# Expert up weights copied on chip by VectorE, and eight expert numbers read in one load on TensorE

## The diff under test

The transfers of up weights go from SyncE's and ScalarE's queues. VectorE copies the up weights of the next body's tiles instead, into the same buffers, between its other copies of a body; it reads the eight expert numbers of that body in one go. TensorE also reads the eight numbers at the start of a body, where it read one ahead of each second product.

```diff
+    def body_experts(eng, i):
+        _, values = nc.values_load_multi_w_load_instructions(s.te[0:1, bass.ds(BT * i, BT)], engines=[eng.engine],
+                                                             min_val=0, max_val=E - 1)
+        return values
...
         @block.sync
-                    for t in range(TB * r, TB * r + TB):
-                        if layer == 0 and t % 2 and not start:
-                            continue
-
-                        wait_apart(sp, hid_ready, BT * i + (t + 1))
-                        e = expert(sp, i, t)
-                        sp.dma_start(wst[t][:, :], W1[:, bass.ds(e, 1), :].rearrange("p e f -> p (e f)"))\
-                          .then_inc(w_load[t], 16)
...
         @block.scalar
-                    if layer == 0 and t % 2 and more:
-
-                        e = expert(act, i + 1, t)
-                        act.dma_start(wst[t][:, :], W1[:, bass.ds(e, 1), :].rearrange("p e f -> p (e f)")).then_inc(w_load[t], 16)
-
-            for start, end in ((0, GB[0] - 1), (GB[0] - 1, BODIES - 1)):
-                if layer == 0 and start:
-
-                    act.wait_ge(s.placed, NG)
-                with act.Fori(start, end) as i:
-                    warm(act, s, i + (BODIES + B - 2 if layer else 1), ACT.Gelu)
-                    body(i, True)
-            body(BODIES - 1, False)
+
+            with act.Fori(0, BODIES - 1) as i:
+                warm(act, s, i + (BODIES + B - 2 if layer else 1), ACT.Gelu)
+                body(i)
+            body(BODIES - 1)
...
         @block.vector
+            def weights(i, t, e, again=True):
+
+                if again:
+                    dve.wait_ge(hid_ready, BT * i + (t + 1))
+                dve.tensor_copy(wst[t][:, :], W1[:, bass.ds(e, 1), :].rearrange("p e f -> p (e f)")).then_inc(w_ready, 1)
+
             def body(i, more):
+                if more:
+                    of_tile = body_experts(dve, i + 1)
+                    for t in range(TB):
+                        weights(i + 1, t, of_tile[t])
                 outputs(i, 0)
                 if more:
                     turned(i + 1, 0)
+                    for t in range(TB, BT - 2):
+                        weights(i + 1, t, of_tile[t])
                     turned(i + 1, 1)
+                    for t in range(BT - 2, BT):
+                        weights(i + 1, t, of_tile[t])
                 outputs(i, 1)
 
+            def first_weights():
+                for t, e in enumerate(body_experts(dve, 0)):
+                    weights(0, t, e, again=False)
+
+            if layer == 1:
+                dve.wait_ge(s.w1_in, 32)
+            first_weights()
...
         @block.tensor
             def first(i, t):
                 r = t // TB
-                pe.wait_ge(w_load[t], 16 * i + (loaded + 16))
+                pe.wait_ge(w_ready, BT * i + (t + 1))
...
-            def second(i, t):
+            def second(i, t, e):
                 r = t // TB
-                e = expert(pe, i, t)
                 pe.wait_ge(gelu_done, BT * i + (t + 1 + RING))
...
             def body(i, more):
 
+                of_tile = body_experts(pe, i)
                 for t in range(BT):
...
-                    second(i, t)
+                    second(i, t, of_tile[t])
```

More of the change, by code:

```diff
@@ L942, in experts @@
     sums = s.sums = Sums(sem, layer)
-    x_load, w_load, loaded = s.x_load, s.w_load, 16 * BODIES * layer
+    x_load, loaded, w_ready = s.x_load, 16 * BODIES * layer, sem("w_ready" + tag)
     (x_turned, xT_ready, hid_ready, gelu_done, y_ready, yb_ready) = (
@@ L971, in _, with loads @@
         def _(sp):
-            def loads(g, n, start=False):
+            def loads(g, n):
                 i = n + BODY0[g]
@@ L998, in _ @@
                 sp.wait_ge(scattered[g], 16 * 2 * TB * GROUPS[g] * (layer + 1))
-                loads(g, 0, start=g == 0)
+                loads(g, 0)
                 if g > 0:
@@ L1047, in _, with body @@
                 warm(act, s, 0, ACT.Gelu)
-            def body(i, more):
+            def body(i):
                 for t in range(BT):
@@ L1841, in build @@
         s.zeroed, s.w0_in, s.w1_in = sem("slots_zeroed"), sem("w0_in"), sem("w1_in")
-        s.x_load, s.w_load = [sem(f"x_load{r}") for r in range(2)], [sem(f"w_load{t}") for t in range(2 * TB)]
+        s.x_load = [sem(f"x_load{r}") for r in range(2)]
         s.stats_sems = [sem(f"stats_{n}") for n in ("st", "mv", "std", "done")]
```

## What the kernel has to compute

```python
# layer 0: 4096 tokens, hidden size 256
topv, topi = jax.lax.top_k(tokens @ router_w.T, 2)
w = softmax(topv)
gate = zeros((T, 8)).at[arange(T)[:, None], topi].add(w)
for e in range(8):
    out += gate[:, e:e + 1] * (gelu(tokens @ w1[e].T) @ w2[e].T)

# layer 1: hidden size 512, two experts and one shared
up = einsum('th,ehi->tei', xf, up_w) + up_b
eo = einsum('tei,eih->teh', gelu(up), down_w) + down_b
combined = einsum('teh,te->th', eo * 0.1, w)
shared = (gelu(xf @ sw_up + sb_up) @ sw_down + sb_down) * 0.1
out = shared + combined
```

## Where the time went without the edit

| what | us |
| --- | --- |
| median of 3 runs | 1029.23 |
| lowest and highest | 1028.68, 1032.94 |
| the profiled execution, its own time | 1029.1 |
| its span in the trace | 1027.3 |
| TensorE busy in the span | 829.8 (81%) |
| VectorE busy | 550.0 (54%) |
| ScalarE busy | 477.6 (46%) |
| GpSimd busy | 413.0 (40%) |

### Profiler output for the unedited kernel

The page is one execution under the profiler, slowest core; times in us unless marked ns, Lnnn a source line. Parts: engine busy times, 40 slices in busy tenths (PEclk is TensorE's granted clock), DMA queues, the critical chain, the costliest instruction groups (busy, mean ns, idle before and its releaser), DMA issues. The chain is left out here.

```text
span 1027.3 us, 20497 instructions
## 1 busy us (share of the span) xinstructions
PE 829.8 (81%) x5585; PEld 608.0 (59%) x5586; DVE 550.0 (54%) x1205; ACT 477.6 (46%) x999; POOL 413.0 (40%) x520
## 2 busy tenths in 40 slices
PE   2698828467844998999999999995729999999994
PEld 1476627356732455556556565553706999899763
DVE  4378624111553898777777777763661111134265
ACT  1465622112211356676776766674312455555420
POOL 1554826727014861323333332221147740700374
PEclk9899959879985899999999999998559999999998
DMA  4930126447513422121321212100003666765222
GB/s 129 339 112 1 42 85 201 144 136 204 175 58 114 139 81 77 47 92 31 105 63 61 98 40 93 43 6 1 1 25 102 224 227 204 238 207 200 78 69 64
DMA packets 102078, 111.94 MB, mean 109 GB/s; under 512 B 12369, under 2 KB 70415, under 8 KB 102031
## 3 DMA queue, kind: packets, MB, share of 16 engines
q1 hardware_dynamic: 88654, 89.85, 27.2%
q0 software_dynamic: 8192, 16.79, 5.8%
q10 hardware_dynamic: 5184, 4.72, 1.4%
HBM read 41.06 MB, written 38.80 MB: 78 GB/s over the span
## 5 line engine op out<-in xcount | busy, mean ns | idle before, releaser
L1563 ACT ACTIVATE Pb<-ps,low 128x512 f32<-128x512 f32 x320 | 216.3, 688 | 133.5 <-PE ps L1662 89.1
L891 POOL DMA_INDIRECT YG<-yslots,slot x128 | 125.7, 982 | 151.0 <-DMA yslots<-yb 113.2
L1441 DVE TENSOR_REDUCE m<-ps 128x4 f32<-128x1024 f32 x128 | 156.0, 1220 | 53.1 <-PE ps L1639 35.3
L1662 PE MATMUL ps<-Q,KZ 128*128 128x128 f32 (+3 forms) x512 | 173.1, 400 | 4.7 <-ACT Pb L1563 4.0
L377 POOL DMA_INDIRECT xslots<-XN,slot x128 | 123.4, 964 | 86.4 <-DVE slot L368 46.4
L1365 POOL TENSOR_SCALAR_AFFINE_SELECT Pb<-Pb 128x512 f32<-128x512 f32 (+1 forms) x84 | 67.6, 804 | 192.4 <-ACT Pb L1563 191.7
L1662 PEld LDWEIGHTS ps<-Q,KZ 128*128 128x128 f32 x512 | 93.4, 193 | 82.6 <-ACT Pb L1563 56.5
L1208 PE MATMUL ps<-xT,wst 128*128 128x128 f32 x960 | 137.4, 281 | 1.4 <-DVE rk L331 0.9
L1060 ACT ACTIVATE hb<-ps,upb 128x128 f32<-128x128 f32 x320 | 91.2, 368 | 76.1 <-PE ps L1208 74.7
L1639 PE MATMUL ps<-KZ,Q 128*128 128x512 f32 x320 | 115.9, 441 | 12.3 <-DMA KZ<-terms 7.5
L1208 PEld LDWEIGHTS ps<-xT,wst 128*128 128x128 f32 x960 | 123.2, 196 | 3.2 <-issue 2.0
(11 more groups left out here) (253 smaller groups left out, 1197.1 us busy)
## 6 DMA issues: line engine op xcount, KB each, us to landing
wst<-up SPq DMA_DIRECT2D x80, 256.0 KB
xt<-xslots SPq DMA_DIRECT2D x40, 256.0 KB
yslots<-yb SPq DMA_DIRECT2D x40, 256.0 KB, 2.4
terms<-high SPq DMA_DIRECT2D x32, 256.0 KB, 2.2
Q<-terms SPq DMA_DIRECT2D x128, 48.0 KB
KZ<-terms SPq DMA_DIRECT2D x128, 48.0 KB
wst<-w1T SPq DMA_DIRECT2D x44, 128.0 KB
wst<-w1T ACTq DMA_DIRECT2D x36, 128.0 KB
```

Source lines behind the costliest of these rows:

```text
L891: pool.indirect_dma_start(out=s.YG[:, TB * w + j, k, :], out_offset=None, in_=s.yslots[group][:, :], in_offset=bass.IndirectOffsetOnAxis(a ...
L1441: w = dve.tensor_reduce(top[:, :, (TB + 1, 3, TB, None, 1)[u]], ps.rearrange("p (t g k) -> p g t k", t=2, g=HG), AX.XY, ALU.max)
L1563: act.activation(Pb[:, NCH * (gg % 2) + c, :], bank(4 + c % 2), ACT.Exp, bias=s.low[:, :], scale=DH ** -0.5)\
L1662: w = pe.matmul(ps[:, col:col + T - kt * P], KZ[:, HG * gg + g, kt * P:kt * P + P], Q2[gg % 2][:, kt * P:T], start=True, stop=not masked)
```

## On the chip

About level: a run takes 0.32% more time than it did.

The changed kernel takes 1031.93 us (median; 1029.91 to 1037.31), the kernel before, run beside it, 1028.65 us (36 executions of each). The ratio is 1.0032, 95% interval 1.0021 to 1.0043: slower by 0.3%, where 1015 us, 1.4% faster, was forecast.

The account below looks back on a forecast made before the run. The prediction took TensorE to set the pace in both expert stages. Layer 0's -15, +3 and +3 us and layer 1's -4 were summed as -13 to -16, giving 1015 us, range 1003 to 1027.

Parts of the forecast that it names:

- the terms of the sum: Layer 0: -15 saved, +3 for TensorE waiting on VectorE's copies, +3 for a later scatter; layer 1: -4.
- a gain of 4: Layer 1: -4 us, the 4.1 us of waits for token loads, as VectorE has room for the copies.
- 12 + 4.2 not cut to 15: Layer 0: about 12 us from idle time at number reads and 4.2 us of short waits, taken as -15.
- the upper end of 16: The whole kernel: the forecast saving was given as -13 to -16 us.
- one longer read a body: Layer 0, six bodies behind the first group: most of 16.6 us "issue" idle saved, less one longer read each, about 12.
- short waits for token loads: Layer 0: 4.2 us saved, as the second token load no longer stands behind four weight transfers.
- the long one: Layer 0, group 1: 19.5 us wait for its scatter, which still ends it, so the first group's gain is lost.
- the sums of the last bodies: Layer 0: eight VectorE copies a body, some 0.25 us each, beside these sums make TensorE wait, about +3 us.
- a scatter slowed by the copies: Layer 0: GpSimd's 0.94 us issues take 1.15 to 1.27 beside VectorE, so the scatter ends about 3 us later.
- The rival that was named: Scatter 8 us later, reads of eight holding TensorE over 1 us in 20 bodies, late sums: 1036 us; slower 0.09.

## Looking back

### Why the prediction was wrong

The prediction was 1015 us (1003 to 1027); the changed kernel took 1031.93 us, against 1028.65 us before. In the profiled executions layer 0 ended 7.1 us sooner, where the terms of the sum make 9; layer 1 lost 10.4 us, where a gain of 4 was forecast. The miss is layer 1's. (The terms of the sum add up to 13 us, or 14 with 12 + 4.2 not cut to 15; nothing in it gives the upper end of 16.)

**The main cause.** The read of eight expert numbers at the start of each body costs TensorE about 15 us in layer 1: 13.2 us in the loop of bodies and the rest ahead of its first second product. From the shared expert's first matmul to the last second product, layer 1 takes 205.6 us in the changed kernel and 190.6 us with the same copies but single reads, one ahead of each second product as in the kernel before. With single reads in layer 1 alone, and the rest of the change kept, the kernel took 1019.4 us, 1.0% under the kernel before.

**The step that failed: the price of the read.** The prediction counted the read as a saving, seven of eight reads less, and charged one longer read a body in layer 0 only (16.6 less 12 us over six bodies, 0.8 us each). In layer 1 it put the read at nothing and gave no reason; in the trace of the kernel before, weight loads for second products idled only 0.6 us on "issue" there (800 to 950 us). But single reads were hidden, not absent: a load of 0.3 us with its register work fits under the matmuls that are queued ahead. The read of eight is 3.0 us of queue work in one piece and only about 1.7 us of matmuls lie ahead of it: about 1.5 us idle in a body, and 12.5 us in nine waits of the loop. Eight reads without a visible wait became one with a wait. When TensorE read two numbers at a time, with more queue time in a body than the read of eight, this left the layer-1 loop at 152.1 us, near the 150.2 us of single reads; the read of eight made it 163.4 us.

**Layer 0: the read was a saving, but a smaller one.** Forecast were 12 us. With the copies kept, the read of eight ends layer 0 at 288.4 us and single reads end it at 295.7 us: 7.3 us, and part of that is shorter waits for token loads (next paragraph). The longer read, charged at 0.8 us a body, was mis-sized here too: each body still idles 2.0 us (11.9 us in six waits). In one of them the read lasts from 243.3 to 246.2 us, and the matmuls queued before it end at 244.4 us, so 1.1 us of it are covered. TensorE's clock also fell after two of these waits (last section).

**Layer 0: taking the transfers off did not end the short waits for token loads by itself.** The prediction took them off (4.2 us) because a token load stood behind four weight transfers in its queue. Without those transfers but with single reads, 19.8 us of such waits are left, 14.6 in the long one, so 5.2 us of short ones. With the read of eight and the transfers kept, 3.7 us of short ones are left (19.0 less 15.3). Only the two together brought them to 0.8 us (19.0 less 18.2). The first line is of the copies with single reads, the second of the read of eight with the transfers:

```profile
PE ps L1208 <- DMA xt<-xslots: 19.8, 6, 14.6
```

```profile
PE ps L1203 <- DMA xt<-xslots: 19.0, 5, 15.3
```

That the read gives the load time by holding TensorE is likely, but not shown. In all, the copies with single reads end layer 0 at 295.7 us, the kernel before at 295.5 us: the transfers are off the queues, but without the other read layer 0 gains nothing.

**Layer 1: what the copies bring was right.** Forecast were 4 us; with single reads the layer takes 190.6 us against 195.2 us before, so 4.6 us, and 0.6 us of waits for token loads are left of 4.1 us. Here the mechanism held as well as the number.

**VectorE and GpSimd: too dear.** The prediction charged 3 us for the copies that, beside the sums of the last bodies, make TensorE wait for VectorE, and 3 us for a scatter slowed by the copies. In layer 0's second group TensorE waited 1.0 us for tokens that VectorE had yet to copy. The scatter's 40 issues, 150 to 212 us of the span, before and after:

```profile
L377 POOL DMA_INDIRECT xslots<-XN,slot x40 | 38.3, 958 | 33.8 <-DVE slot L368 21.9 <-issue 11.9
```

```profile
L377 POOL DMA_INDIRECT xslots<-XN,slot x40 | 38.6, 964 | 34.4 <-DVE slot L368 22.6 <-issue 11.9
```

The mean rose from 958 to 964 ns, 0.3 us in all; that the scatter began 0.7 us later cost more. Together they make 1.0 us. So some 4 of the 6 us charged were not lost, which made up for part of what the longer read cost above its charge: that layer 0 came near its forecast is in part luck. The copies were sized well: 0.42 us median for 512 columns (estimate 0.42), 0.285 us for 256 (estimate 0.25). The Trainium skill, page "SBUF — State Buffer", section "SBUF: two separate sides", says that an fp32 copy within SBUF on VectorE keeps GpSimd from writing the descriptors of its transfers. The trace agrees only faintly: two issues beside the first copies of layer 1 took 1.08 us instead of 0.96, and the layer-0 scatter lost the 0.3 us.

```profile
764.55 2.91 DVE L1100 COPY wst<-up 128x512 f32 x8 [4.12 <-issue]
...
765.49 1.08 POOL L377 DMA_INDIRECT xslots<-XN,slot  x1 [0.30 <-issue]
...
766.87 1.08 POOL L377 DMA_INDIRECT xslots<-XN,slot  x1 [0.30 <-issue]
```

**The rival that was named.** The prediction's way to the slow side held the right mechanism, a read that holds TensorE over 1 us in each of 20 bodies, but tied it to an 8 us slower scatter and to late sums, and gave it a small chance. That one mechanism, in layer 1 alone, was enough to undo the gain; neither the slower scatter nor late sums came.

### What to carry to other kernels

In this kernel a register read cost its engine next to nothing while it was shorter than the work already queued: reads of 1.1 us ahead of every other second product left layer 1's loop within 1.9 us of single reads, and a read of 3.0 us behind 1.7 us of matmuls cost 1.5 us a body. Before several reads are put into one, add up the whole piece, the load and the work on each number, and hold it against what is queued at that place; fewer reads in longer pieces can be worse than many short ones. Whether the same read of eight would be hidden at a place with more work queued was not tried. "No idle time at this instruction" in a profile says that it is hidden now, not that a longer one would be. Two parts of one change are priced apart, and by stage: here one part gained in layer 0 and lost in layer 1.

### What was not expected of the hardware

A load of numbers from SBUF into TensorE's registers took a median of 302 ns for one number, 544 ns for two and 594 ns for eight, beside the copies; the register work for each number, 0.29 us, is what made the piece long. Single reads, with the copies:

```profile
L973 PEldq TENSOR_LOAD <-te x160: 296/302/721, 154.1 to 954.0; - x160
```

The Trainium skill, page "DMA: Bandwidth & Descriptors", section "Latency and other measured facts", gives about 600 ns as the floor of `tensor_load`; the TENSOR_LOAD of one number took half of that here. Beside the weight transfers the load of eight rose to 995 ns; why was not tried.

The read of eight also cost some clock in layer 0. Behind the long wait, the mean granted clock was 0.96 in the kernel before (213.65 to 296 us), and 0.96 again with the copies and single reads; it was 0.92 in the changed kernel (214.85 to 289 us) and 0.92 with the read of eight and the transfers kept. Behind two of the six idle times at the read, of 2.05 and 2.54 us, groups of four matmuls that take 0.61 us elsewhere took 1.06 us, at a granted clock of 0.50 (247.5 to 250.2 us; 1.2 GHz). The five groups behind the idle time of 2.05 us took 3.9 us (247.00 to 250.86) instead of the 2.2 us of five groups at the full clock, so the two places together cost about 3 us, an estimate from these starts. Behind the other four they kept their 0.61 us.

```profile
246.48 0.68 PE L1219 MATMUL ps<-xT,wst 128*128 128x128 f32 x4 [2.05 <-issue]
247.00 0.83 PE L1230 MATMUL ps<-w2T,hb 128*128 x4
247.62 1.06 PE L1219 MATMUL ps<-xT,wst 128*128 128x128 f32 x4
```
